# Scores from raw rows with centred router weights, and the second router's first blocks scored during the last recurrence

**Trace summary.** One profiled execution on the slowest core, in us unless ns is written; L12 is line 12 of the kernel. 1 busy time (PEld: TensorE's weight loads), 2 busy tenths in 40 slices (PEclk: granted clock), 3 DMA queues, 4 the chain that ended last, 5 costly groups with the idle time before them and its releaser, 6 DMA issues.

```text
span 1121.6 us, 19391 instructions
## 1 busy us (share of the span) xinstructions
PE 814.6 (73%) x5196; PEld 675.9 (60%) x5197; DVE 835.2 (74%) x1986; ACT 466.1 (42%) x834; POOL 685.0 (61%) x787
## 2 busy tenths in 40 slices
PE   5479999999785983389637964402067679999993
PEld 4469999999344443244434433302046579999993
DVE  6766555555949999899989999898836855555565
ACT  4354444443355453624652465201124544444441
POOL 1136777764039873698859895999600067767752
PEclk9989999999895976579566966655665789999997
DMA  9101111114101000000000000000025011111135
GB/s 375 76 17 49 47 47 47 47 45 147 41 0 39 19 0 1 0 20 0 1 0 1 1 0 1 0 0 0 0 87 214 1 43 48 47 44 49 47 77 204
DMA packets 16216, 52.82 MB, mean 47 GB/s; under 512 B 5464, under 2 KB 5856, under 8 KB 15392
## 3 DMA queue, kind: packets, MB, share of 16 engines
q1 hardware_dynamic: 7072, 33.57, 7.9%
q0 software_dynamic: 9088, 18.63, 5.6%
HBM read 35.53 MB, written 16.65 MB: 47 GB/s over the span
## 4 chain that ended last, share of the span: by engine, by line
PE 47%; DVE 37%; POOL 7%; ACT 4%; issue 4%; DMA 0%; DVEq 0%; ACTq 0%; POOLq 0%; PEldq 0%
PE gate_up_ps L549 23%; PE xt_eo_ps L559 11%; DVE gate_up_ps L1548 5%; DVE arena L1542 4%; DVE arena L1529 3%; DVE arena L1503 3%; DVE xt_eo_ps L1539 3%; PE turn L489 2%; DVE arena L1532 2%; PE turn L507 2%; PE turn L610 2%; POOL arena L1736 2%; PE xt_eo_ps L536 1%; PE turn L481 1%; ACT arena L796 1%
## 5 line engine op out<-in xcount | busy, mean ns | idle before, releaser
L549 PE MATMUL gate_up_ps<-arena 128*128 128x128 f32 x2272 | 279.7, 277 | 0.0
L549 PEld LDWEIGHTS gate_up_ps<-arena 128*128 128x128 f32 x2272 | 267.8, 194 | 0.0
L1675 POOL DMA_INDIRECT arena<-xn_dram,token_of x142 | 140.3, 988 | 173.4 <-DVE token_of L1265 129.2
L1691 POOL DMA_INDIRECT y_dram<-arena,dest_of x142 | 144.2, 1015 | 92.6 <-issue 51.6
L819 ACT ACTIVATE arena<-gate_up_ps 128x512 f32<-128x512 f32 x142 | 84.8, 597 | 168.0 <-PE gate_up_ps L549 168.0
L559 PE MATMUL xt_eo_ps<-arena 128*128 x1136 | 150.2, 275 | 1.3 <-DVE arena L1302 1.3
L559 PEld LDWEIGHTS xt_eo_ps<-arena 128*128 128x128 f32 x1136 | 138.3, 192 | 1.7 <-issue 1.7
L1293 DVE TENSOR_TENSOR arena<-arena,gate_up_ps 128x512 f32<-128x512 f32 x142 | 97.5, 687 | 53.5 <-ACT arena L819 34.9
L1309 DVE COPY arena<-arena 128x512 f32 x142 | 61.4, 432 | 78.9 <-issue 78.7
L1823 POOL TENSOR_TENSOR arena<-states,arena 128x512 f32<-128x512 f32 x64 | 81.3, 1270 | 54.1 <-DVE arena L1503 35.4
L825 ACT ACTIVATE arena<-arena 128x512 f32 x142 | 89.6, 631 | 57.8 <-PE gate_up_ps L549 56.5
(11 more groups left out here) (253 smaller groups left out, 1542.5 us busy)
## 6 DMA issues: line engine op xcount, KB each, us to landing
arena<-y_dram SPq DMA_DIRECT2D x16, 512.0 KB, 4.7
xn_dram<-arena SPq DMA_DIRECT2D x10, 512.0 KB, 10.2
arena<-gate_wt SPq DMA_DIRECT2D x2, 2048.0 KB, 10.2
arena<-up_wt SPq DMA_DIRECT2D x2, 2048.0 KB, 14.8
arena<-down_wt SPq DMA_DIRECT2D x2, 2048.0 KB, 19.9
arena<-xn_dram,token_of POOLq DMA_INDIRECT x142, 2.6
y_dram<-arena,dest_of POOLq DMA_INDIRECT x142, 2.3
X<-hidden SPq DMA_DIRECT2D x4, 512.0 KB, 6.2
```

The lines of the kernel that those rows point to most:

```text
L549: last = pe.matmul(ps[:, k % 2, c * P:(c + 1) * P], weights[:, k % 2, c * P:(c + 1) * P], xsT[:, k % 2, :], start=True, stop=True)
L1675: pool.indirect_dma_start(out=rows[:, k, :], out_offset=None, in_=xn_dram, in_offset=bass.IndirectOffsetOnAxis(ap=token_of[:, j:j + 1], ax ...
L1691: pool.indirect_dma_start(out=y_dram, out_offset=bass.IndirectOffsetOnAxis(ap=dest_of[:, j:j + 1], axis=0), in_=eo[:, j % STORES, :], in_o ...
```

**Timings so far.**

| | us |
|---|---|
| median of 3 runs | 1125.67 (1123.01 to 1126.11) |
| the profiled execution, its own time | 1123.41 |
| its span in the profile | 1121.6 |
| busy: PE / DVE / POOL / ACT | 814.6 / 835.2 / 685.0 / 466.1 |
| first router, to the first expert matmul | 0 to 78.7 |
| first experts | 78.7 to about 279 |
| attention | about 279 to 833.9 |
| second router | 833.9 to 905.2 |
| second experts and the end | 905.2 to 1121.6 |

**Task.**

```python
def _L0_ffn_ref(x, router_w, gate_w, up_w, down_w):
    logits = xf @ router_w.T
    probs = softmax(logits); topk_p, topk_i = top_k(probs, 2)
    topk_p = topk_p / topk_p.sum(-1, keepdims=True)
    for e in range(8):
        sel = topk_i == e
        mean_w = (topk_p * sel).sum() / count(sel)      # 0 for an empty expert
        out += sel.any(-1) * ((silu(xf @ gate_w[e].T) * (xf @ up_w[e].T)) @ down_w[e].T) * mean_w
...
x = x + 0.5 * _L0_ffn_ref(_layernorm(x), ...)
x = x + _L0_attn_ref(_layernorm(x), ...)     # rotation by angles (cos, sin), a 16-head delta-rule state, output gate
x = x + 0.5 * _L0_ffn_ref(_layernorm(x), ...)
```

**Modification.** Raw rows are turned instead of normalised ones. The router's weights are centred over the 128 inputs (each expert's mean is taken off), so the mean of a row drops out of its scores; the scale 1/std is multiplied in after the maximum has been subtracted. All normalised rows, which only the gather reads, are written by ScalarE, 16 before the exponential and 16 after it. In the second router, blocks 0 to 2 are turned and scored during block 3's recurrence, and the picks of blocks 0 and 1 are made in its tail. In the attention, TensorE reduces the angles of blocks 1 to 3 by a matmul, in place of two VectorE passes; ScalarE takes their absolute value. In the first block the root and the normalising of blocks 1 to 3 come ahead of `first_spread`.

```diff
@@ TensorE, router
+                        if phase:
+                            pe.wait_ge(att_free, n + 2)
+                        else:
+                            pe.wait_ge(x_in[n], 16)
...
-                                last = pe.transpose(turn[:, u % 2, b * P:(b + 1) * P], rx[:, n, 4 * half + b, :],
+                                last = pe.transpose(turn[:, u % 2, b * P:(b + 1) * P], X[:, n * B + 4 * half + b, :],
...
-                            last = pe.matmul(turn[:, u % 2, b * E:(b + 1) * E], rxT[:, n % 2, b, :], rout_w[:, :],
+                            last = pe.matmul(turn[:, u % 2, b * E:(b + 1) * E], turned_rows(phase, n)[:, b, :],
+                                             rout_c[:, :], start=True, stop=True)
@@ TensorE, attention
+                        pe.matmul(bank(U + u), ident, ang, start=True, stop=False)
+                        for k in range(2):
+                            last = pe.matmul(bank(U + u), turn_w[:, k, :], cos_a, start=False, stop=(k == 1))
...
+                    else:
+                        scores_of(RING_EARLY, 1, EARLY_ORDER)
                     project(n, ring_of_project(n))
@@ ScalarE
+            def normalised_rows(phase, n0, n1):
+                for n in range(n0, n1):
+                    act.wait_ge(r_bias, 2 * phase + n // 2 + 1)
+                    for b in range(B):
+                        m = n * B + b
+                        last = act.activation(rx[:, n, b, :], X[:, m, :], ACT.Identity, bias=spreads[:, 2, m:m + 1],
+                                              scale=spreads[:, 1, m:m + 1])
+                    last.then_inc(r_rows, 1)
+
+            def router(u, phase):
+                normalised_rows(phase, 0, 2)
                 act.wait_ge(shifted, 2 * (phase + 1))
                 act.activation(router_tmp[:, 2], router_tmp[:, 1], ACT.Exp).then_inc(exps_ready, 1)
+                normalised_rows(phase, 2, NB)
 
                 act.wait_ge(turned, u + 1)
                 counts = turn[:, u % 2, :].rearrange("p (k m e) -> p k m e", k=2, e=E)
...
-                        if b == 6:
+                        if b == 4:
                             act.wait_ge(late_sums, 1)
...
-                act.activation(cos_a, cos_a, ACT.Sin, bias=quarter).then_inc(sines_done, 1)
+                act.activation(cos_a, cos_a, ACT.Sin, bias=quarter, scale=-1.0 if n else 1.0).then_inc(sines_done, 1)
...
+                        scores_of(RING_EARLY, 1, EARLY_ORDER)
                         for row in range(B + 1):
                             recurrence_side(n, row)
@@ VectorE, picks and router
+                link(dve.tensor_tensor(z_h, z_h, per_tile(spreads[:, 1, ms]), ALU.mult))
...
+                else:
+                    rows_moments(3, 1)
+                    rows_spreads(1, 1)
+                dve.wait_ge(turn_free, u + RING_CREDIT)
+                picks(1, phase)
@@ VectorE, attention
-                first_spread()
                 dve.wait_ge(late_std, 1)
                 reciprocal_spreads(1, NB)
...
+                first_spread()
...
-                    dve.wait_ge(pairs_used, n)
+                    u = ring_of_stage(n) + TURN_USE
+                    dve.wait_ge(turned, u + 1)
+                    dve.tensor_scalar(ang, turn[:, u % 2, :], PI_DOWN, -PI_DOWN, ALU.min, ALU.max).then_inc(
+                        ang_reduced, 1)
+                    return
...
-            ANGLES_AT = 20
+            ANGLES_AT = (14, 18, 18, None)
...
+                else:
+                    rows_moments(0, 1)
+                    rows_moments(1, 1)
...
+                else:
+                    rows_moments(2, 1)
+                    rows_spreads(0, 1)
+                    dve.wait_ge(turn_free, HALF_DONE[1] + RING_CREDIT)
+                    picks(0, 1)
```

More of the change, by code:

```diff
@@ L98 @@
 STORES = 4
-ROUTER_ORDER = (("T", 0), ("T", 1), ("L", 0), ("T", 2), ("L", 1), ("T", 3), ("L", 2), ("L", 3))
+FIRST_ORDER = (("T", 0), ("T", 1), ("L", 0), ("T", 2), ("L", 1), ("T", 3), ("L", 2), ("L", 3))
+EARLY_ORDER = (("T", 0), ("L", 0), ("T", 1), ("L", 1), ("T", 2), ("L", 2))
+LAST_ORDER = (("T", 3), ("L", 3))
+TURN_USES = 3
+ROUTER_TURNS = TURN_USES * NB
 HALF_TURNS = 8
-ROUTER_TURNS = 3 * NB
-ROUTER_USES = ROUTER_TURNS + 4
+PICK_USES = 4
+EARLY_USES = TURN_USES * (NB - 1)
 PAIRS = PAIR_ROWS * NPAIR
@@ L109 @@
 PROJECT_USES = 11
-BLOCK_USES = STAGE_USES + PROJECT_USES
+TURN_ROW = 5
+TURN_USE = 2 + 8 + 5 + TURN_ROW + 1
+LATER_USES = STAGE_USES + 1
+BLOCK_USES = LATER_USES + PROJECT_USES
 PAIR_ORDER = (2, 0, 1, 3, 4)
@@ L115 @@
 RING_ROUTER1 = 0
-RING_ATT = ROUTER_USES
-RING_ROUTER2 = RING_ATT + NB * BLOCK_USES
+RING_ATT = ROUTER_TURNS + PICK_USES
+RING_ROUTER2 = RING_ATT + NB * BLOCK_USES - 1 + EARLY_USES
+RING_PICKS = (ROUTER_TURNS, RING_ROUTER2 + TURN_USES)
 def ring_of_stage(n):
@@ L125, in ring_of_project @@
 def ring_of_project(n):
-    return RING_ATT + STAGE_USES + n * BLOCK_USES + (STAGE_USES if n + 1 < NB else 0)
+    return (EARLY_USES if n + 1 == NB else 0) + RING_ATT + STAGE_USES + n * BLOCK_USES + (LATER_USES if n + 1 < NB else 0)
+RING_EARLY = ring_of_project(NB - 1) - EARLY_USES
+HALF_DONE = (HALF_TURNS, RING_EARLY + TURN_USES * NB // 2)
 def uses_of(k, bufs):
@@ L197, in macaron_kernel @@
         rout_w = sb("rout_w", [P, E])
+        rout_c = sb("rout_c", [P, E])
         lc = sb("lc", [P, L_END])
@@ L231, in macaron_kernel @@
         ys = [late_rows[:, 0], late_rows[:, 1], early[:, 0], early[:, 1]]
+        restart = ffn.take(E * TILES).rearrange("p (e m) -> p e m", e=E)
         rxT_space = ffn.take(2 * B * P)
@@ L249, in macaron_kernel @@
         ang = att.take(BB * P)
+        scores = ang[:, 0:TILES * E].rearrange("p (m e) -> p m e", e=E)
         sin_a, cos_a = ang, att.take(BB * P)
@@ L307, in macaron_kernel @@
         xn = sb("xn", [P, B, D])
+        turn_w = sb("turn_w", [P, 2, P])
         xnT = sb("xnT", [P, B, KT - 1 + P])
@@ L355, in macaron_kernel @@
         xn_stored = sem("xn_stored")
-        r_rows, r_rows_late, r_var, r_std, r_bias, rxT_ready = (
-            sem(n) for n in ("r_rows", "r_rows_late", "r_var", "r_std", "r_bias", "rxT_ready"))
+        r_rows, r_var, r_std, r_bias, rxT_ready, rout_summed, rout_ready = (
+            sem(n) for n in ("r_rows", "r_var", "r_std", "r_bias", "rxT_ready", "rout_summed", "rout_ready"))
         rows_in = [sem(f"rows_in{k}") for k in range(R)]
@@ L369, in macaron_kernel @@
         heads_in, k_squared, k_summed = sem("heads_in"), sem("k_squared"), sem("k_summed")
+        folded = sem("folded")
         halo_ready, pairs_used, vec_ready, vec_squared, chain_done = (
@@ L469, in ln_turns, with turned_rows, scores_of @@
                     last.then_inc(turned, 1)
-            def router(u0, phase):
-                u = u0
-                for kind, n in ROUTER_ORDER:
+            def turned_rows(phase, n):
+                return xn[:, :, :] if phase else rxT[:, n % 2]
+            def scores_of(u, phase, order):
+                for kind, n in order:
                     if kind == "T":
-                        pe.wait_ge(r_rows, NB * phase + n + 1)
+                        if phase:
+                            pe.wait_ge(att_free, n + 2)
+                        else:
+                            pe.wait_ge(x_in[n], 16)
                         for half in range(2):
-                            if half:
-                                pe.wait_ge(r_rows_late, NB * phase + n + 1)
                             pe.wait_ge(turn_free, u + 1)
                             for b in range(4):
-                                last = pe.transpose(turn[:, u % 2, b * P:(b + 1) * P], rx[:, n, 4 * half + b, :],
+                                last = pe.transpose(turn[:, u % 2, b * P:(b + 1) * P], X[:, n * B + 4 * half + b, :],
                                                     ident)
@@ L485, in router @@
                     else:
+                        pe.wait_ge(rout_ready, 1)
                         pe.wait_ge(rxT_ready, 2 * (NB * phase + n + 1))
@@ L618, in stage @@
                         u += 1
+                    if n and b == TURN_ROW:
+                        pe.wait_ge(turns_in, 2 * (n + 1))
+                        pe.wait_ge(turn_free, U + u + 1)
+                        pe.matmul(bank(U + u), ident, ang, start=True, stop=False)
+                        for k in range(2):
+                            last = pe.matmul(bank(U + u), turn_w[:, k, :], cos_a, start=False, stop=(k == 1))
+                        last.then_inc(turned, 1)
+                        assert u == TURN_USE
+                        u += 1
                 pe.wait_ge(ctrl_ready, CTRL * n + 2 * B)
@@ L647, in stage @@
                 u += 1
-                assert u == STAGE_USES
+                assert u == STAGE_USES + (n > 0)
             def project(n, U):
@@ L727, in _ @@
             pe.wait_ge(consts_ready, 1)
-            router(RING_ROUTER1, 0)
```

(143 more changed lines are left out.)

4 lines of the change are left out of this document (removed).

**Predicted.** TensorE bounds the two expert stages, unchanged; the gain lies in waits before and between them. 12.5 - 3.5 + 5 + 7.5 = 21.5 us, less 2 for contention, gives 1106 us, 8 in 10 between 1096 and 1118.

**Effect.** The kernel now needs 1.4% less time.

The changed kernel took 1106.89 us (median of 4 runs, 1105.44 to 1108.76), against 1125.6 us before (median of 4). The ratio on record is 0.9858, 95% interval 0.9836 to 0.9880; the quotient of these two medians is 0.9834. The forecast was 1106 us. The profiled execution took 1106.35 us, with a span of 1104.5 us (before: 1121.6 us).

The account below looks back on a forecast made before the run.

Parts of the forecast that it names:

- Second router: Second router: only block 3 left to turn and score, ScalarE's rows before the counts, counts near 856; gain about 12.5 us.
- First router: First router: scores end near 29, then 15 us on ScalarE put the counts near 45 against 41.57; loss 3 to 4 us.
- 2 us for contention: Taken off the sum: GpSimd's weight preparation waits longer for the rows and meets the first router's VectorE work; 2 us.
- Attention start: Attention start: root two rows earlier and VectorE normalising before the spread let the decays start some 5 us earlier.
- Recurrences of blocks 0 to 2: VectorE, their bound, loses three of four angle passes, each 0.7 to 1.2 us: near 2.5 us a block, 7 to 8 in all.
- Block 3's extra scores and picks: Block 3's recurrence: the added scores and picks fall into idle time, with no term in the sum.
- The strongest way to the other side: ScalarE's rows cost over 10 us in each router and early scores hold up block 3's recurrence: 1130 us; slower 0.06.

**Why the prediction was right.**

The main cause of the measured outcome is the second router: it became 14.0 us shorter (71.3 to 57.3 us) of the 17.1 us by which the profiled span shrank. Blocks 0 to 2 are turned and scored while block 3's recurrence runs, so only block 3 is left when the attention ends. With only these early scores put back behind the attention, the counts came 32.0 us after the last block instead of 20.7, and the kernel took 1116.0 us instead of 1106.9. That is 11.3 of the 14.1 us by which the counts came sooner after the block. The other 2.9 us are a balance: with all scores behind the attention, raw rows brought their end from 28.3 to 17.5 us behind the block, and the way from there to the counts, with ScalarE's rows in it, grew from 6.6 to 14.5 us.

Point by point:

- *Second router, a gain of 12.5 us and not 20, because ScalarE's 32 rows stand before the counts.* Right. The scores were forecast 7 us behind the complete block, and came at 6.5; the counts at 22, and came at 20.7. With 28 of the 32 rows left out the counts came 14.1 us behind the block, 20.8 us sooner than before the change: about the 20 that the rows held back. The kernel took 1101.8 us. The rows cost 6.6 us on the path and not the 12.3 us of their own duration.
- *First router, a loss of 3 to 4 us by the same rows.* Right up to the counts: 45.31 against a forecast of 45 and 41.57 before (the scores came at 30.9, forecast 29). What failed is the size of the term beside it, "2 us for contention". GpSimd's preparation of the attention's weights waits for the last normalised rows, so it now ran exactly beside the chain behind the counts, and a scan of 0.70 us took 3.74. With that preparation begun 19 us earlier, the first expert matmul started at 81.8 us instead of 86.3, and the kernel took 1104.3 us. The term was 4.5 us.
- *Attention start, 5 us, by a root two rows earlier and normalising before the spread.* Right: 5.9 us. The forecast did not name what the order does: the normalising passes ran ahead of GpSimd's rotation, at 1.2 us each. With the old order and the old place of the root put back they started 7.5 us later and took 2.4 to 3.3 us each, the decays started 6.3 us later and the kernel took 1111.9 us. The shares of the two are not shown.
- *Recurrences of blocks 0 to 2, 7 to 8 us for three passes fewer.* The sum was near (6.6 us), by luck: two errors stood against each other. The twelve passes of before took 13.6 us and the three that stayed 2.1, so 11.5 us were freed, more than forecast: the forecast took 0.7 to 1.2 us a pass, and those of blocks 2 and 3 ran at 1.05 to 1.65 us. And VectorE waited 7.0 us for GpSimd's read terms, where before it waited for none. With three passes a block put in again the wait for GpSimd fell to 0.3 us. The difference of these two is 4.5 us. The rest is VectorE work that the change does not touch and that also became shorter: its busy time fell by 13.4 us (293.25 to 279.90), 1.8 more than the passes, of which 1.1 is one pass over the decays that took 1.38 us before, beside GpSimd, and 0.29 after, with GpSimd idle. Its idle time grew by 6.7 us.
- *Block 3's extra scores and picks fall into idle time.* Right: the picks of blocks 0 and 1 ended at 822.3, before TensorE's last projection was there, and VectorE still waited 5.3 us for TensorE in block 3 (10.4 before). Block 3 grew by 1.6 us all the same, from TensorE's clock in that projection, which is told below; it did so too with the early scores put back behind the attention.
- *The strongest way to the other side, rows costing over 10 us in each router and scores that hold up block 3.* Neither came: in the first router the way from the scores to the counts grew by 7.9 us, of which 4.1 were made good by earlier scores, and the rows cost 6.6 us in the second; block 3 was as long with the early scores as with them put back behind the attention (148.3 us).

The forecast time is 0.9 us off, and that is closer than its terms: the first router lost 2 us more than was allowed for and block 3 1.6, the recurrences gained 0.9 less, the second router gained 1.5 more and the attention's start 0.9. Between the two traces the gain is 17.1 us, where the sum was 19.5. Part of the closeness is luck: the median before lies 2.2 us above the execution that was traced, the median after only 0.5.

**What to carry to other kernels.**

Work that needs only finished blocks can be done while the last block is still in its serial stage; what counts is the work that is left after the last block, here one block of four. When work is moved off a chain, ask which engine inherits it and whether that engine stands later in the same chain: 12.3 us of rows cost 6.6, because the rest lay over work that VectorE had to do meanwhile. And look for what was released by the moved work: a preparation on GpSimd that waited for the rows slid onto VectorE's critical chain and cost 4.5 us with one wait.

**What the runs showed of the hardware.**

VectorE and GpSimd slowed each other. The scan with two inputs in SBUF that started 0.50 us into GpSimd's 3.68 us pass took 3.74 us, against 0.70 us alone, and ended 0.55 us behind that pass. Three normalising passes over 1024 elements took 9.1 us beside GpSimd's rotation and 3.5 us ahead of it; a rotation pass took 3.32 us beside them and 2.35 us behind them. The Trainium skill, page "SBUF — State Buffer", section "Who interferes with whom", states that the port pair shared by VectorE and GpSimd is an exclusive lock, that a VectorE instruction with two SBUF inputs contends for it with a GpSimd instruction that reads SBUF, and that the order of issue decides which of them blocks. By that rule the scan would end about its own length, 0.70 us, behind the pass; the 0.55 us of the trace are near it.

TensorE's granted clock differed in the last projection, with the same matmuls. Busy time by stretch (PE, PEld, DVE, ACT, POOL, then the clock, DMA share and GB/s), before:

```profile
822.00:828.30 6.30, 5.99 (x13) 3.01 (x14) 0.00 (x0) 0.72 (x2) 0.00 (x0) 0.53 0.00 0
828.30:832.00 3.70, 3.51 (x12) 1.36 (x11) 0.84 (x2) 0.00 (x0) 0.00 (x0) 0.87 0.00 0
```

and after:

```profile
816.50:822.60 6.10, 6.03 (x13) 3.05 (x14) 5.15 (x25) 0.60 (x1) 0.00 (x0) 0.50 0.00 0
822.60:828.50 5.90, 5.74 (x13) 2.43 (x11) 0.81 (x2) 0.00 (x0) 0.00 (x0) 0.50 0.00 0
```

Before, the mean of the last stretch was 0.87, mostly at 2.4 GHz, and the three steps of the projection's second half took 1.41, 1.05 and 1.10 us in the chain; after, the clock stayed at 0.50, 1.2 GHz, and they took 1.71, 2.00 and 2.02 us: 2.2 us more. In the stretch before, TensorE was busy for 5.99 of 6.30 us where the clock then rose, and for 6.03 of 6.10 us where it did not. With the early scores put back behind the attention the clock was 0.50 there too. With them in place, and three more passes a block over the angles on VectorE, the three steps took 1.71, 1.05 and 1.10 us, nearly as before the change. So the early scores do not decide it; what does stays open.
